# Range flag from TensorE transposes and VectorE, and part of the first key head's loads ahead of it

### What is the reference?

```python
xn = layernorm(x)                                  # x: 2048 tokens x 512, eps 1e-5
q = (xn @ Wq).reshape(2048, 4, 4, 32)              # 16 query heads in 4 groups, D = 32
k = (xn @ Wk).reshape(2048, 4, 32); v = (xn @ Wv).reshape(2048, 4, 32)
scores = einsum('bqhgd,bkhd->bhgqk', q, k) / sqrt(32)      # causal mask, softmax
s = einsum('bhgqk,bkhd->bqhgd', softmax(scores), v).reshape(2048, 512) @ Wo
logits = xn @ gate_w.T + gate_b                    # 8 experts, the best 2, softmax of the two
f = xn @ W.T + b + sum over the 2 experts of gate * lora_B @ (lora_A @ xn)   # rank 16
out = x + s * silu(f)
```

### What does the change do?

The reduction of the two norms across partitions leaves GpSimd. VectorE clips them at 1e30, TensorE transposes each of the two columns into one row of a bank between the second and third tile of the last block's dense layer, and VectorE reduces the rows, multiplies and compares, after its gate chain. GpSimd's memsets of the ones rows come ahead of the flag. SyncE issues the loads of k_stack 0 (3 DMAs) and q_stack 0 and 1 (6 DMAs), 256 KB each, ahead of the flag; the shift rows of those two and everything else come behind it. Where the branch is taken, those loads are waited for and then repeated.

```diff
@@ -326,14 +328,34 @@
                 store_qk(jb)
 
 
+            def load_k(h, loaded):
+
+                for row, part in enumerate((0, 1, 0)):
+                    sp.dma_start(k_stack[h % 2][row * D:(row + 1) * D, :].bitcast(F32), k_scr[part, h]
+                                 ).then_inc(loaded, 16)
+
+            def load_q(h, j, loaded):
+
+                for row, part in enumerate((0, 0, 1)):
+                    sp.dma_start(q_stack[j][row * D:(row + 1) * D, :, :].bitcast(F32),
+                                 q_scr[part, h, :, :, j * TB:(j + 1) * TB].rearrange("g d t -> d g t")
+                                 ).then_inc(loaded, 16)
+
+
             sp.wait_ge(S["xn_ready"], NT)
+            sp.wait_ge(S["k_stored"], 2 * 16 * NB)
+            load_k(0, k_loaded[0])
+            sp.wait_ge(q_stored[0], 2 * 16 * NB)
+            for j in range(AHEAD):
+                load_q(0, j, q_loaded[j])
             sp.wait_ge(S["q_done"], KV * NB)
             sp.wait_ge(S["shift_zeroed"], 16)
-
-            sp.wait_ge(S["k_stored"], 2 * 16 * NB)
-            for h in range(KV):
+            for h in range(1, KV):
                 sp.wait_ge(q_stored[h], 2 * 16 * NB)
             with out_of_range(sp):
+                sp.wait_ge(k_loaded[0], 48)
+                for j in range(AHEAD):
+                    sp.wait_ge(q_loaded[j], 48)
                 with sp.Fori(0, KV) as h:
                     for j in range(NB):
                         n = h * NB + j
@@ -353,6 +375,9 @@
                                          ).then_inc(S["shift_stored"], 16)
                         sp.wait_ge(S["shift_stored"], n * 32 + 32)
                         sp.sem_inc(S["passed"], 1)
+                load_k(0, S["range_loaded"])
+                for j in range(AHEAD):
+                    load_q(0, j, S["range_loaded"])
 
             def scored_to(h, j):
 
@@ -361,16 +386,13 @@
             for h in range(KV):
                 if h >= 2:
                     scored_to(h - 2, NB - 1)
-                for row, part in enumerate((0, 1, 0)):
-                    sp.dma_start(k_stack[h % 2][row * D:(row + 1) * D, :].bitcast(F32), k_scr[part, h]
-                                 ).then_inc(k_loaded[h % 2], 16)
+                if h:
+                    load_k(h, k_loaded[h % 2])
                 for j in range(NB):
                     if h:
                         scored_to(h - 1, j)
-                    for row, part in enumerate((0, 0, 1)):
-                        sp.dma_start(q_stack[j][row * D:(row + 1) * D, :, :].bitcast(F32),
-                                     q_scr[part, h, :, :, j * TB:(j + 1) * TB]
-                                     .rearrange("g d t -> d g t")).then_inc(q_loaded[j], 16)
+                    if h or j >= AHEAD:
+                        load_q(h, j, q_loaded[j])
                     sp.dma_start(q_stack[j][SUM_ROWS:KROWS, :, :].bitcast(F32), shift_scr[j, h]
                                  ).then_inc(q_loaded[j], 16)
 
@@ -422,13 +444,10 @@
             split(wo_raw, wo_s, "wo_loaded", 3, "wo_split")
 
 
-            pool.wait_ge(S["norm_made"], 2)
-            pool.partition_all_reduce(norm2_max[:, :], norm2[:, :], P, RMAX).then_inc(S["bound_chain"], 1)
-            pool.wait_ge(S["bound_chain"], 1)
-            pool.tensor_tensor(bound[:, :], norm2_max[:, 0:1], norm2_max[:, 1:2], ALU.mult).then_inc(S["bound_chain"], 1)
-            pool.wait_ge(S["bound_chain"], 2)
-            pool.tensor_scalar(flag[:, :], bound[:, :], (SAFE / SCALE) ** 2 / 1.05, None, ALU.is_gt
-                               ).then_inc(S["flag_made"], 1)
+            pool.wait_ge(S["xn_ready"], NT)
+            for s in range(2):
+                pool.memset(k_stack[s][SUM_ROWS:KROWS, :].bitcast(F32), 1.0).then_inc(S["stacks_made"], 1)
+            pool.wait_ge(S["stacks_made"], 2)
 
             with out_of_range(pool):
 
@@ -449,10 +468,6 @@
                 pool.wait_ge(S["range_reduced"], KV * NB)
 
 
-            pool.wait_ge(S["xn_ready"], NT)
-            for s in range(2):
-                pool.memset(k_stack[s][SUM_ROWS:KROWS, :].bitcast(F32), 1.0).then_inc(S["stacks_made"], 1)
-            pool.wait_ge(S["stacks_made"], 2)
             for k in range(NS):
                 if diag(k) >= 0:
 
@@ -637,6 +652,13 @@
                 pe.wait_ge(S["wT_split"], 1)
                 for t in range(TT):
                     tokens(bank[t], t, wT_s, E, False)
+                    if last_block and t == 1:
+
+                        pe.wait_ge(S["norms_taken"], NB * 2)
+                        pe.wait_ge(S["bound_chain"], 1)
+                        for i in range(2):
+                            last = nc.tensor.transpose(bank[4][0:1, i * P:(i + 1) * P], norm2[:, i:i + 1], ident[:, :])
+                        last.then_inc(S["norm_flat"], 1)
                     if t == 2:
                         pe.wait_ge(S["xa_made"], jb + 1)
                         pe.wait_ge(S["norms_taken"], jb * 2 + 2)
@@ -849,6 +872,8 @@
                 if last:
                     v.reduce_max(norm2[:, 0:1], qnorm[:, :], AX.X).then_inc(S["norm_made"], 1)
                     v.reduce_max(norm2[:, 1:2], knorm[:, :], AX.X).then_inc(S["norm_made"], 1)
+                    dve.wait_ge(S["norm_made"], 2)
+                    v.tensor_scalar(norm2[:, :], norm2[:, :], FULL, None, ALU.min).then_inc(S["bound_chain"], 1)
 
 
                 link = [0]
@@ -894,6 +919,17 @@
                                           ag[:, t, 0:ER].rearrange("p (e r) -> p e r", e=NE), w, ALU.mult)
                 ins.then_inc(S["xa_made"], 1)
                 assert link[0] == NCHAIN, link[0]
+                if last:
+
+                    dve.wait_ge(S["norm_flat"], 1)
+                    v.reduce_max(norm2_max[0:1, :], bank[4][0:1, 0:2 * P].rearrange("p (a t) -> p a t", a=2), AX.X
+                                 ).then_inc(S["bound_chain"], 1)
+                    dve.wait_ge(S["bound_chain"], 2)
+                    v.tensor_tensor(bound[0:1, :], norm2_max[0:1, 0:1], norm2_max[0:1, 1:2], ALU.mult
+                                    ).then_inc(S["bound_chain"], 1)
+                    dve.wait_ge(S["bound_chain"], 3)
+                    v.tensor_scalar(flag[0:1, :], bound[0:1, :], (SAFE / SCALE) ** 2 / 1.05, None, ALU.is_gt
+                                    ).then_inc(S["flag_made"], 1)
                 dve.wait_ge(S["xah_ready"], jb + 1)
                 v.tensor_tensor(xaT[1][:, :], bank[7], xaT[0][:, :].bitcast(F32), ALU.subtract
                                 ).then_inc(S["xal_ready"], 1)
```

More of the change, by code:

```diff
@@ L49 @@
 NEG = -3.0e38
+FULL = 1.0e30
+AHEAD = 2
 WARM_UP = 20
@@ L167, in program @@
             "gate_chain picked gate_diff gate_exp xa_made xaT_done xah_ready xal_ready f_done f_taken g_ready "
-            "norm_chain norm_made bound_chain flag_made "
+            "norm_chain norm_made norm_flat bound_chain flag_made "
             "range_loaded range_scored range_link causal_made range_reduced shift_made shift_stored "
@@ L670, in _ @@
                         last.then_inc(S["range_scored"], 1)
+                pe.wait_ge(S["range_loaded"], KV * 48 * (NB + 1) + 48 + 48 * AHEAD)
             pe.wait_ge(S["stacks_made"], 2)
```

### Where does the old version spend its time?

How to read it: one execution, slowest core, us unless ns; L and a number is a source line. 1 busy time by engine, 2 the same in 40 slices (tenths; PEclk the granted TensorE clock), 3 DMA queues, 4 the chain that set the end, 5 groups by cost and what they waited for, 6 DMA issues and landing times.

```text
span 540.5 us, 8730 instructions
## 1 busy us (share of the span) xinstructions
PE 512.6 (95%) x3324; PEld 315.7 (58%) x3324; DVE 382.3 (71%) x448; ACT 345.1 (64%) x694; POOL 118.2 (22%) x103
## 2 busy tenths in 40 slices
PE   6998999999995999999999999999999999998997
PEld 5787888888873445454444444444444444546885
DVE  6476374464241879898878897978997888997554
ACT  4432342423304889898789798789798888895220
POOL 2560000000022322301320302330302330308440
PEclk9799999999997999999999999999999999998999
DMA  7870320501429621007212008203001000012552
GB/s 229 325 301 4 117 79 0 187 7 51 144 57 220 154 49 37 25 0 160 55 27 54 7 2 179 60 1 61 1 18 44 1 1 1 1 66 111 176 175 97
DMA packets 23578, 44.38 MB, mean 82 GB/s; under 512 B 2768, under 2 KB 3792, under 8 KB 23120
## 3 DMA queue, kind: packets, MB, share of 16 engines
q1 hardware_dynamic: 23536, 43.82, 28.3%
HBM read 28.87 MB, written 14.94 MB: 81 GB/s over the span
## 4 chain that ended last, share of the span: by engine, by line
PE 85%; DVE 6%; DMA 2%; issue 2%; ACT 2%; SPq 1%; POOL 0%; DVEq 0%; POOLq 0%; ACTq 0%
PE banks L687 27%; PE banks L711 22%; PE banks L602 11%; PE banks L744 9%; PE banks L619 8%; PE banks L708 4%; PE banks L721 3%; PE banks L572 2%; DVE acc L965 1%; ACT prob L545 1%; DMA g_all<-in_wq 1%; DMA q_stack<-shift_scr 1%; DVE sumT L973 1%; PE banks L588 1%; DVE meanvar L794 1%
## 5 line engine op out<-in xcount | busy, mean ns | idle before, releaser
L545 ACT ACTIVATE prob<-banks 128x512 f32<-128x512 f32 (+1 forms) x560 | 274.8, 616 | 54.0 <-PE banks L687 52.1
L965 DVE TENSOR_TENSOR acc<-acc,prob 128x2048 f32<-128x2048 f32 (+1 forms) x84 | 198.2, 2359 | 14.1 <-ACT prob L545 5.6
L687 PE MATMUL banks<-q_stack,k_stack 98*128 98x512 f32 (+1 forms) x560 | 154.9, 415 | 7.5 <-DMA q_stack<-shift_scr 7.4
L687 PEld LDWEIGHTS banks<-q_stack,k_stack 98*128 98x128 f32 x560 | 100.5, 190 | 93.1 <-ACT prob L545 56.4
L711 PE MATMUL banks<-prob,v_all 128*32 128x512 f32 (+3 forms) x1280 | 137.1, 533 | 7.4 <-DVE sumT L973 7.4
L462 POOL TENSOR_SCALAR_AFFINE_SELECT prob<-prob 128x512 f32<-128x512 f32 x64 | 70.7, 1116 | 237.3 <-ACT prob L545 237.3
L711 PEld LDWEIGHTS banks<-prob,v_all 128*32 128x32 f32 x1280 | 35.1, 109 | 64.1 <-issue 31.4
L965 DVE TENSOR_TENSOR acc<-prob 128x2048 f32<-128x2048 f32 (+1 forms) x16 | 34.4, 2148 | 1.0 <-POOL prob L462 1.0
L973 DVE STREAM_TRANSPOSE sumT<-banks 128x512 f32<-128x512 f32 x16 | 11.5, 717 | 32.1 <-PE banks L721 32.1
L708 PE MATMUL banks<-prob,ones 128*32 128x128 f32 (+3 forms) x352 | 28.4, 394 | 0.0
L619 PE MATMUL banks<-wT_h,xT_h 128*128 128x512 f32 x64 | 25.8, 403 | 0.0
(11 more groups left out here) (137 smaller groups left out, 593.4 us busy)
## 6 DMA issues: line engine op xcount, KB each, us to landing
q_stack<-q_scr SPq DMA_DIRECT2D x48, 256.0 KB
x_re<-in_x SPq DMA_DIRECT2D x4, 1024.0 KB, 6.2
out<-o_st SPq DMA_DIRECT2D x16, 256.0 KB, 2.0
x_all<-in_x SPq DMA_DIRECT2D x3, 1024.0 KB, 16.5
k_stack<-k_scr SPq DMA_DIRECT2D x12, 256.0 KB, 7.0
x_all<-in_x SPq DMA_DIRECT2D x4, 256.0 KB, 3.4
g_all<-in_wq SPq DMA_DIRECT2D x1, 1024.0 KB, 7.5
g_all<-in_wT SPq DMA_DIRECT2D x1, 1024.0 KB, 14.0
```

Source lines behind the costliest of these rows:

```text
L545: a(p[:, g0:g1, c0:c0 + TB - first_q(k)], score_out(e), ACT.Exp, scale=SCALE).then_inc(S["exp_done"], 1)
L687: last = mm_(score_out(e), k_stack[h % 2][:, i * P:(i + 1) * P], q_stack[j][:, g0:g1, first_q(k):TB], start=True, stop=True)
L965: v.tensor_tensor(to[:, :, q0:TB], before[:, :, q0:TB], p[:, :, c0:c0 + TB - q0], ALU.add).then_inc(S["added"], 1)
```

### How long did it take before?

| | |
|---|---|
| time, median of 3 runs | 541.67 us (540.48 to 542.41) |
| time of the profiled execution | 542.18 us |
| its span | 540.5 us |
| TensorE busy | 512.6 us (95%) |
| VectorE busy | 382.3 us (71%) |
| ScalarE busy | 345.1 us (64%) |
| GpSimd busy | 118.2 us (22%) |
| granted TensorE clock, mean | 0.984 |

### What was predicted before the run?

TensorE's 7.37 us wait bounds the start of attention; with 0.3 us for transposes and 1.2 us for flag and jump, scores start 5.8 us earlier: 541.67 - 5.8 = 535.9 us, range 534.2 to 537.9 us.

### Faster or slower?

Faster: a run takes 1.1% less time than it did.

| | before | after |
|---|---|---|
| time, median (4 runs each) | 541.08 us (539.36 to 542.41) | 534.59 us (534.11 to 536.93) |
| profiled execution, its span | 542.18 us, 540.5 us | 534.11 us, 532.4 us |
| mean granted TensorE clock | 0.984 | 0.994 |

The ratio is 0.989 (0.9849 to 0.9932): 6.5 us were gained where 5.8 us were forecast.

The account below looks back on a forecast made before the run.

Parts of the forecast that it names:

- What bounds the place: Start of block 4's attention: TensorE idles 7.37 us for a serial chain through flag, loads and shift rows; scores 5.8 us earlier.
- the nine early loads: SyncE's loads ahead of the flag: some 10.8 us with issue and shift rows before, in by about 154 us now.
- TensorE's jump over the branch: Between stage A and first scores: TensorE's own flag reading and jump, hidden before by the wait, cost 1.2 us.
- Stage B then follows as before: After the first scores: still bound by TensorE and ScalarE, so the whole 5.8 us reaches the end.
- The clock: First scores: TensorE's clock should no longer fall to 0.50, but ScalarE sets the pace, so nothing is counted.
- The rival: At TensorE's jump: code fetch takes GpSimd's 7.09 us, scores start at 168.3 us, about 541.8 us; within 0.3% had chance 0.04.

### Why was the prediction right, and where two of its terms missed?

**What bounds the place: right, and the main cause.** The forecast was that TensorE, at the end of stage A, waited 7.37 us for one serial chain (GpSimd's flag, SyncE's issue, the loads, the shift rows), and that the change takes the chain off TensorE's path. It did: the flag stood at 151.2 us instead of 156.3 us, the nine loads were issued from 141.3 us on instead of from 157.4 us on, and TensorE's idle time between the last LoRA matmul and the first scores went from 7.37 us to nothing. The gain is made ahead of the first unit's sums: everything from there to the end took 360.9 us in both profiled executions (and 359.9 us in a second one of the kernel before). One estimate on the way was short: the nine early loads were to take 10.8 us. With the stack loads behind them held back, the DMA share was 1.00 up to 154.5 us and 0.47 in the half us behind it, so they took some 13 us from the first issue at 141.8 us, and were still in over 4 us before the first scores (159.45 us in that trace).

**Both halves are needed, and more than as a sum.** With the flag moved and the ones rows early, but all loads behind the flag, the kernel took 538.33 us; with the loads early, but flag and ones rows as before, 537.02 us; with loads and ones rows early and the flag left on GpSimd, 536.74 us; the whole change gave 534.59 us. From the start of block 4's projections to the first unit's sums the first gained 1.6 us and the second 2.7 us, together 4.3 us, and the whole change 6.1 us. The traces show three reasons. With the loads early and the ones rows still behind the flag, the scores waited for those rows, 3.7 us. With the loads beside it, GpSimd's gap between its cross-partition reduction and the product of the norms grew from 7.1 us to 11.0 and 11.5 us, so the early loads delay a flag made there. And even a short wait could let TensorE's clock fall: behind waits of 2.8, 3.1 and 3.7 us it stood at 0.50 under 3.4, 9.9 and 5.9 us of work, and behind the kernel before's waits of 7.4 and 7.3 us, in its two traces, under 4.5 and 5.7 us. So the wait's length alone does not set that loss. With no wait left it stayed at 1.00 through the first unit's scores in the kernel after. GpSimd's gap resembles a cost that the Trainium skill describes: in "GPSIMD Engine Reference", section "2.1 Instruction dispatch", it puts the first call of a freshly loaded kernel at approximately 6 us more, with no instruction in the profile. The trace has 7.09 and 7.14 us on an idle DMA, which agrees in kind, and 11.0 to 11.5 us on a loaded one; that it is such a load is not shown by the trace, which says only "issue".

**TensorE's jump over the branch: mis-sized.** The forecast kept 1.2 us for TensorE reading the flag and jumping, from SyncE's 1.1 us. It measured nothing in the kernel after: last LoRA matmul at 158.76 us, first scores at 158.98 us, the spacing of any two LoRA matmuls. The flag had been there for 7.5 us by then. So the scores came 7.3 us earlier and not 5.8 us.

**"Stage B then follows as before": wrong by 1.2 us.** The forecast let the whole earlier start reach the end. From the first scores to the first unit's sums it took 12.5 us instead of 11.3 us. VectorE's first sum of probabilities started 7.6 us after ScalarE's first exp instead of 4.4 us, though its mask had been done for 3.3 us. With VectorE's jump over the branch left out it started 4.4 us after it; with the jump kept and the DMA engines left all but idle from about 155 to 164 us, by holding back the third and fourth query stack, it started 4.8 us after it, and the unit ended 1.6 us earlier (533.08 us). An instruction packet of 8 KB that goes with VectorE's jump came 0.9 us after VectorE's last instruction of stage A with the DMA idle, and 4.6 us after it in the kernel after. So VectorE's code behind its jump came late, through DMA engines that the stack loads kept at a share of 0.93 to 1.18 from 158 to 168 us; before, TensorE's long wait had covered that. The 1.6 us are a difference of single traces: the kernels' times overlap within their scatter, and the time without VectorE's jump, 534.44 us, shows no gain, since in its trace TensorE's clock fell for 3.4 us of the same unit. The Trainium skill, in "Runtime: NRT & Kernel Launch", section "Terms", describes each engine's instruction memory as a FIFO refilled in blocks of 16 KiB; the traces agree in kind, with instruction packets of 16 KB on one queue among the loads, but those of the queue that goes with VectorE's jump are of 8 KB.

**The clock: nearly right.** Nothing was counted for TensorE's clock no longer falling, since ScalarE set the pace there. ScalarE's first 23 exps took 10.98 us before and 10.95 us after. Where neither clock nor late code disturbed, with the DMA quiet, the first unit took 10.9 us from its first scores, instead of 11.3 and 11.8 us in the two traces of the kernel before: a term of 0.4 to 0.9 us was left out.

**The sum.** The two misses have opposite signs, 1.5 us too little gained and 1.2 us lost, and nearly cancel, which is luck: 5.8 us forecast, 6.1 us in the traces, 6.5 us in the medians (541.08 to 534.59 us). The time lay near the low end of the range. The rival, TensorE's jump taking 7 us to get its code, did not come up, but its mechanism did, on VectorE, whose first sum came 3.2 us later than before.

### What carries over to other kernels?

Where several steps stand in one chain ahead of an engine, ask for each step what the others' new place does to it: early loads slowed a flag that was made on GpSimd, and delayed the code behind another engine's jump. An engine that a wait had covered (here VectorE's jump) must be looked at again once the wait is gone, and loads that nobody needs yet are best held back until such jumps are over: holding back the third and fourth query stack ended the first unit 1.6 us earlier in its trace. Read two traces from a mark ahead of the change, since 2 us of their difference may be scatter.

### What did the runs show of the hardware that was not expected?

- GpSimd's unnamed gap between a partition_all_reduce and the next elementwise operation was 7.09 and 7.14 us with the DMA share near 0, and 11.02 and 11.51 us with it at about 1.
- A jump taken by VectorE did not delay its first instruction behind it (2.9 us after ScalarE's first exp with the jump and without), but its second came 3.3 us after its mask was ready with the DMA share at 0.93 to 1.18, 1.0 us in another kernel with the share at about 1.06, 0.5 us with the engines idle, and 0.1 us without the jump.
- A jump of TensorE's sequencer with the flag made 7.5 us before cost its array nothing: its matmuls on both sides of it were 0.22 us apart.
- Behind waits of 2.8 to 7.4 us TensorE's clock stood at 0.50 under 3.4 to 9.9 us of work, the most behind one of 3.1 us.
- TensorE's clock fell to 0.50 for 3.4 us in one trace (165.2 to 168.6 us, with VectorE's branch left out) while TensorE showed as busy throughout, and the same work in the kernel after left it at 1.00. Why it fell there is open.
- The same instructions of stage A ended up to 2 us apart between executions.
